# A gated attention and ternary feed-forward kernel: all five instruction streams re-ordered, weight and power work moved between VectorE, ScalarE and GpSimd

## The chip, the cores and the metric

The kernel runs on one core of one Trainium2 chip. The metric is the device time of one execution in microseconds, as the median of several runs. Five engines take part, each with its own stream of instructions that it works off in order: TensorE (PE), VectorE (DVE), ScalarE (ACT), GpSimd (POOL), and SyncE (SP), which issues most transfers. They meet only at semaphores, so an instruction that waits holds up everything behind it on its own engine.

## What is computed

For 16 sequences of 128 rows and 256 features, a cross-attention with a gate, then a feed-forward layer with ternary weights and 8-bit activations, with a gate. The reference, cut to what matters:

```python
def xattn(h, memory, mask):                       # 16 x 128 x 256
    scores = einsum('bsd,bmd->bsm', h, memory) / sqrt(256)
    attn = softmax(where(mask, scores, -1e30))
    return where(any(mask), einsum('bsm,bmd->bsd', attn, memory), 0)

def bitlinear158(x, w, b):
    xq = act_quant(rms_norm(x))                   # 127 levels by the row's largest |x|
    wq = weight_quant(w)                          # -1, 0, 1 times mean |w|
    return einsum('bsd,od->bso', xq, wq) + b

def ffn(x, w1, b1, ln_g, ln_b, w2, b2):           # 256 -> 1024 -> 256
    h = gelu(silu(bitlinear158(x, w1, b1)))
    return bitlinear158(layer_norm(h, ln_g, ln_b), w2, b2)

x = x + tanh(g_xattn) * xattn(layernorm(x), ctx, mask)
x = x + tanh(g_ffn) * ffn(layernorm(x), ...)
```

## The kernel before, in words

One tile is one sequence (128 rows on the partitions). Tiles go in batches of four, batch n being tiles 4n to 4n+3; behind the layer norm of the feed-forward part the last batch is cut in two (12, 13 and 14, 15; `BATCHES`). There is no loop in the program: the order on each engine is the written order of calls of small helpers, one list per engine, each helper with its waits on semaphores. The names below are those helpers.

**Front of a batch (attention and the first quantisation).** DVE takes mean and variance (`x_stats`, L915), POOL centres the rows (`centre_x`, L384) and computes 1/sqrt(variance) with a power (`powers_x`, L391, and three small operations about it). PE transposes x and ctx (`turn`, L717 and L719), ACT copies that from PSUM (`copy_xc`, L543), PE forms the scores (`scores`, L729 to L731), DVE their row maxima (`row_max`, L924), ACT the exponentials (`softmax`, L550); PE turns these (`turn_probs`, L735), ACT copies them (`copy_probs`, L557), PE reads out (`read_out`, L739), and DVE scales and adds to x (`gate`, L935 to L939, and `attended`, L949). Then `x1_stats` (L955, L959), `centre_x1` (L965), `row_max1` (L970), `levels1`, `quantise1` (L996) on DVE, `powers_x1` (L400 to L406: three small operations and a power) on POOL, `scales1` (L985 to L989) on DVE. PE turns the quantised rows (`turn_q1`, L744), DVE copies them (`copy_q1`, L1003).

**The first product.** The bias is added as a product: `inverse_parts` (POOL, L414 to L424, five small operations) splits the inverse scale of a row in three bf16 parts, PE turns them (`turn_inverse`, L750), DVE copies them (`copy_inverse`, L1009), and `inner` (PE) has for each half of 512 columns two products with the weight (L770) and one with the bias rows (L771). That third product contracts over `KB` = 16 rows, nine of which hold parts:

```python
for c in range(DC):
    pe.matmul(z, qT[:, t % RING, c, :], w1T[:, c, h * HALF:(h + 1) * HALF], start=(c == 0), stop=False)
last = pe.matmul(z, rT[:, t % RING, :], b1_rows[:, h * HALF:(h + 1) * HALF], start=False, stop=True)
```

PSUM holds the result of two tiles at a time (`ps_z`), so `inner` of a tile waits for `silu` two tiles before.

**The feed-forward part.** ACT: `silu` (L566), `gelu` with row sums (L571), `variance` (L585), `square` (L591). A change between exponential, silu and gelu costs ACT a table load (ACT_TABLE_LOAD). DVE: `mean` (L1014), `norm` (L1025), `norm2` (L1031), `row_max2` (L1036), `levels2`. POOL: `powers_h` and `powers_y` (two small operations and a power each, L439 to L443 and L456 to L460), `quantise2` (L449), `residual` (L433). The 16-bit result is turned by a transposing transfer on SP's queue (`turn_q2`, L298), for tiles 12 to 15 by PE and `copy_q2` (L779, L1058). PE forms the second product (`result`, L800 and L803), DVE finishes (`scales2`, L1051 and L1053, `finish`, L1066), SP stores. The buffers of this part are rings: 8 tiles for `hg` and `hy`, 4 for `q2`.

**Weights.** ACT sums absolute values (`abs_weights`, L528) and rounds (`round_weights`, L536); DVE clips the first weight (`clip_w1`, L1085), PE turns it, DVE copies it (`copy_w1`, L1092). DVE clips the second in three operations (`clip_w2`, L1098 and L1100), and SP turns it by two transposing transfers (`turn_w2`, L283).

## Time and profile before

| | us |
|---|---|
| median of 3 runs (lowest, highest) | 192.98 (192.09, 194.61) |
| the profiled execution | 190.24 |
| its span, first to last instruction | 188.2 |
| busy: PE, DVE, ACT, POOL | 118.4, 132.4, 112.3, 90.5 |
| mean granted clock of TensorE | 0.719 |

The profile is of one execution. A row of the timeline gives the start and the time taken, then engine, line of the kernel, operation, output and inputs, and the number of merged instructions; in square brackets stands how long the engine was idle before and what ended that. Buffer numbers are left out of names, so `c` is `c1` or `c2`. A granted clock of 1.00 is 2.4 GHz, one of 0.50 is 1.2 GHz.

### The profile page before, as it was taken

The numbers are of one execution on the slowest core, as the hardware profiler recorded it, in microseconds if no ns is written. First come the engines' busy times: TensorE is split into PE (matmuls) and PEld (weight loads), VectorE is DVE, ScalarE is ACT, GpSimd is POOL, SyncE is SP. The second block draws the span as 40 slices with busy tenths as digits, with TensorE's granted clock in tenths as the row PEclk, the third lists the DMA queues.
The fourth block names the chain that finished last, engine by engine and source line by source line (L and its number), as shares of the span: only waits on it lengthen the run. The fifth ranks groups of instructions, "written<-read, shape, count | busy, mean of one in ns | idle before, by whom it ended". The sixth has DMA issues, their size and how long they took to land.

```text
span 188.2 us, 1983 instructions
## 1 busy us (share of the span) xinstructions
PE 118.4 (63%) x534; PEld 65.0 (35%) x540; DVE 132.4 (70%) x272; ACT 112.3 (60%) x189; POOL 90.5 (48%) x163
## 2 busy tenths in 40 slices
PE   0059995397979721999989369810679505933093
PEld 0048773164534210168236132200313203512082
DVE  1407589829883899992355964899949899765954
ACT  2066993103789995268989902698955999122200
POOL 6294505673295569107202349005970049959340
PEclk9999999559999955555555858975555765585569
DMA  3993398000600000002900000000770007800113
GB/s 97 324 384 118 104 259 311 4 0 0 113 0 3 0 0 0 0 0 49 174 0 2 0 3 0 2 0 13 138 183 0 0 0 135 185 18 0 57 56 111
DMA packets 23420, 13.38 MB, mean 71 GB/s; under 512 B 15593, under 2 KB 22897, under 8 KB 23410
## 3 DMA queue, kind: packets, MB, share of 16 engines
q1 hardware_dynamic: 22960, 13.13, 25.9%
q10 hardware_dynamic: 450, 0.14, 0.5%
q8 instruction: 4, 0.07, 0.1%
q14 instruction: 6, 0.05, 0.1%
HBM read 7.48 MB, written 2.10 MB: 51 GB/s over the span
## 4 chain that ended last, share of the span: by engine, by line
POOL 23%; PE 23%; issue 21%; DVE 19%; DMA 4%; ACT 4%; SPq 4%; DVEq 0%; POOLq 0%; ACTq 0%
POOL q L449 8%; PE ps_z L770 5%; DMA x_all<-in_x_dram 4%; PE ps_z L771 3%; SPq L290 3%; ACT hg L571 2%; DVE q L996 2%; PE ps_f L739 2%; DVE amax L970 2%; PE ps_f L729 2%; DVE x_st L915 2%; POOL rstd_h L443 2%; DVE x_all L949 2%; POOL rrms L460 2%; PE ps_f L717 1%
## 5 line engine op out<-in xcount | busy, mean ns | idle before, releaser
L449 POOL TENSOR_SCALAR q<-hy,c 128x1024 f16<-128x1024 f32 x16 | 23.0, 1437 | 39.5 <-DVE c L1045 38.5
L800 PE MATMUL ps_o<-w2T,q2T 128*128 128x256 bf16 x56 | 12.5, 400 | 31.3 <-DMA q2T<-q 19.1
L566 ACT ACTIVATE hg<-ps_z,a 128x1024 f32<-128x1024 f32 x16 | 17.5, 1112 | 21.1 <-PE ps_z L771 21.0
L1025 DVE SCALAR_TENSOR_TENSOR hy<-hg,nmu,lng 128x1024 f32<-128x1024 f32 x16 | 26.4, 1692 | 0.4
L770 PE MATMUL ps_z<-w1T,qT 128*128 128x512 bf16 x58 | 22.6, 469 | 4.0 <-DVE rT L1009 1.0
L1031 DVE SCALAR_TENSOR_TENSOR hy<-hy,rstd_h,lnb 128x1024 f32<-128x1024 f32 x16 | 19.9, 1276 | 6.2 <-POOL rstd_h L443 6.2
L591 ACT ACTIVATE junk<-hy 128x1024 bf16<-128x1024 f32 x16 | 16.7, 1048 | 12.2 <-DVE hy L1031 12.1
L800 PEld LDWEIGHTS ps_o<-w2T,q2T 128*128 128x128 f16 x56 | 7.1, 137 | 35.4 <-DMA q2T<-q 19.7
L1036 DVE TENSOR_REDUCE amax<-hy 128x1 f32<-128x1024 f32 x16 | 18.7, 1207 | 0.0
L585 ACT ACTIVATE junk<-hg,nmu 128x1024 bf16<-128x1024 f32 x16 | 18.2, 1138 | 0.8 <-DVE nmu L1014 0.8
L571 ACT ACTIVATE hg<-hg 128x1024 f32<-128x1024 f32 x16 | 16.7, 1045 | 0.0
L800 PE MATMUL ps_f<-w2T,q2T 128*128 128x256 bf16 x72 | 15.1, 384 | 0.0
L771 PE MATMUL ps_z<-b_rows,rT 16*128 16x512 bf16 x32 | 14.9, 466 | 0.0
L543 ACT ACTIVATE xcT<-ps_f 128x512 f32<-128x512 f32 x12 | 6.8, 590 | 12.4 <-PE ps_f L719 12.4
L717 PE MATMUL ps_f<-ident,x_c 128*128 128x128 f32 x24 | 6.9, 385 | 11.2 <-POOL x_c L384 9.7
L433 POOL TENSOR_TENSOR x_all<-x_all,b2g 128x256 f32<-128x256 f32 x16 | 11.1, 727 | 0.0
L915 DVE BATCH_NORM_STATS2 x_st<-x_all 128x6 f32<-128x256 f32 x16 | 5.7, 413 | 6.7 <-DMA x_all<-in_x_dram 6.7
L800 PEld LDWEIGHTS ps_f<-w2T,q2T 128*128 128x128 f16 x72 | 8.8, 132 | 4.5 <-DMA q2T<-q 0.9
L400 POOL TENSOR_TENSOR ve<-m_mv,eps_g 128x4 f32<-128x4 f32 x4 | 1.2, 288 | 18.8 <-DVE m_mv L959 18.8
L949 DVE SCALAR_TENSOR_TENSOR x_all<-ps_f,rgate,x_all 128x256 f32<-128x256 f32 x12 | 5.1, 478 | 6.8 <-PE ps_f L739 6.7
L771 PEld LDWEIGHTS ps_z<-b_rows,rT 16*128 16x128 bf16 x32 | 3.0, 93 | 18.5 <-issue 18.5
L739 PE MATMUL ps_f<-ctx_all,probsT 128*128 128x256 f32 x24 | 7.7, 476 | 0.7 <-ACT probsT L557 0.7
(157 smaller groups left out, 273.0 us busy)
## 6 DMA issues: line engine op xcount, KB each, us to landing
hy<-in_L_ffn_w_dram SPq DMA_DIRECT2D x2, 1024.0 KB, 9.5
out_dram<-x_all SPq DMA_DIRECT2D x8, 256.0 KB, 2.3
x_all<-in_x_dram SPq DMA_DIRECT2D x3, 512.0 KB, 9.9
...
```

The costliest lines, as they stand in the source:

```text
L449: pool.tensor_scalar(q2[:, t % QR, :], hy[:, t % RING, :], c2[:, t:t + 1], MAGIC, ALU.mult, ALU.add)\
L566: act.activation(hg[:, t % RING, :], ps_z[:, 2 * zb:2 * zb + 2, :].rearrange("p b f -> p (b f)"), ACT.Silu, scale=a1[:, t:t + 1]).then_inc ...
L571: act.activation(hg[:, t % RING, :], hg[:, t % RING, :], ACT.Gelu, accum_out=sum_h[:, t:t + 1])\
L585: act.activation(scratch(s_sv, t + 1), hg[:, t % RING, :], ACT.Square, bias=nmu[:, t:t + 1], accum_out=sum_v[:, t:t + 1]).then_inc(s_sv, 1)
L591: act.activation(scratch(s_sy, t + 1), hy[:, t % RING, :], ACT.Square, accum_out=sum_y[:, t:t + 1]).then_inc(s_sy, 1)
L739: pe.matmul(ps_value(t), probsT[:, t % RING, :], ctx_all[:, t, :], start=True, stop=True).then_inc(s_pv, 1)
L770: pe.matmul(z, qT[:, t % RING, c, :], w1T[:, c, h * HALF:(h + 1) * HALF], start=(c == 0), stop=False)
L771: last = pe.matmul(z, rT[:, t % RING, :], b1_rows[:, h * HALF:(h + 1) * HALF], start=False, stop=True)
L800: last = pe.matmul(to, q2T[:, t % QR, k, :], w2T[:, k, :], start=(k == 0), stop=(t >= BY_PE and k == FC - 1))
L1025: dve.scalar_tensor_tensor(out=hy[:, t % RING, :], in0=hg[:, t % RING, :], scalar=nmu[:, t:t + 1], in1=lng[:, :], op0=ALU.add, op1=ALU.mul ...
L1031: dve.scalar_tensor_tensor(out=hy[:, t % RING, :], in0=hy[:, t % RING, :], scalar=rstd_h[:, t:t + 1], in1=lnb[:, :], op0=ALU.mult, op1=ALU ...
L1036: dve.tensor_reduce(amax2[:, t:t + 1], hy[:, t % RING, :], AX.X, ALU.max, apply_absolute_value=True)\
```

## The change

- **Order.** The lists of calls of all five engines are written anew.
- **Loads.** SP issues the first weight before everything else, then x of batch 0, the second weight, ctx of batch 0. The gates and the second bias come on SP's queue, before on ACT's. `store(0, 2)` stands ahead of `turn_q2(5)`; ctx of batch 3 stands behind `turn_w2`.
- **Powers.** Each chain on POOL is cut to its one power (`power_x`, `power_x1`, `power_h`, `power_y`). What stood before the power goes to DVE as one two-operation instruction: behind `x_stats` and `x1_stats`, and as `spread` and `mean_square`. The scale 1/16 goes into `centre_x`, the attention gate into `copy_probs`; `gate` loses one operation and is now `weight_rows`.
- **Second weight.** ACT's rounding and DVE's three clips are replaced by six operations on POOL (`ternary_w2`).
- **Centring of x1** for batches 2 and 3 goes from DVE to POOL.
- **Bias product.** `KB` is 128, so r_part, rT and b1_rows have 128 rows, all but nine of them zero. Two clearing operations go from POOL to DVE.

```diff
-KB = 16
+KB = P
...
-            load_x(0, 2, ld_xa)
-            load_ctx(0, 2, ld_ca)
-            load_x(2, 4, ld_xb)
-            load_ctx(2, 4, ld_cb)
-            sp.dma_start(w1_in, w1.rearrange("(k p) d -> p k d", p=P)).then_inc(ld_w1, 16)
-            sp.dma_start(w2_in, w2.rearrange("(k p) i -> p k i", p=P)).then_inc(ld_w2, 16)
+            load_w1()
+            load_x(0)
+            load_w2()
+            load_ctx(0)
+            load_x(1)
+            load_b2()
+            load_x(2)
+            load_x(3)
+            load_ctx(1)
+            load_gates()
...
-            for t in range(0, 8):
+            load_ctx(3)
+            for t in range(0, 5):
                 turn_q2(t)
             store(0, 2)
+            for t in range(5, 12):
+                turn_q2(t)
             store(2, 4)
...
-            def powers_x1(n):
-                pool.wait_ge(s_mmv, n + 1)
-                pool.tensor_tensor(ve1[:, cols(n)], m_mv[:, cols(n), 1], eps_g[:, :], ALU.add).then_inc(s_pool1, 1)
...
+            def power_x1(n):
+                pool.wait_ge(s_ve1, n + 1)
+                pool.tensor_tensor(f1[:, cols(n)], ve1[:, cols(n)], power_g[:, :], ALU.pow).then_inc(s_f1, 1)
...
+            def centre_x1(n):
+                pool.wait_ge(s_mnm, n + 1)
+                for t in tiles(n):
+                    last = pool.tensor_scalar(x1_c[:, t % RING, :], x_all[:, t, :], m_nm[:, t:t + 1], 1.0, ALU.add, ALU.mult)
+                last.then_inc(s_x1c[n], 1)
+
+            def ternary_w2():
+                pool.wait_ge(s_wunit, 2)
+                for h in range(2):
+                    pool.tensor_scalar(w2_in[:, h, :], w2_in[:, h, :], winv[:, 1:2], ROUND32, ALU.mult, ALU.add)\
+                        .then_inc(s_w2r, 1)
+                for h in range(2):
+                    pool.wait_ge(s_w2r, h + 1)
+                    pool.tensor_scalar(w2_in[:, h, :], w2_in[:, h, :], ROUND32 + 1.0, ROUND32 - 1.0, ALU.min, ALU.max)\
+                        .then_inc(s_w2r, 1)
+                for h in range(2):
+                    pool.wait_ge(s_w2r, h + 3)
+                    pool.tensor_scalar(w2_q[:, h, :], w2_in[:, h, :], -ROUND32, 1.0, ALU.add, ALU.mult).then_inc(s_w2q, 1)
...
+            def power_h(i):
+                a, b = BATCHES[i]
+                pool.wait_ge(s_vh, i + 1)
+                pool.tensor_tensor(rstd_h[:, a:b], ve_h[:, a:b], power_g[:, 0:b - a], ALU.pow).then_inc(s_rstdh, 1)
...
+            def spread(i):
+                a, b = BATCHES[i]
+                dve.wait_ge(s_sv, b)
+                dve.tensor_scalar(ve_h[:, a:b], sum_v[:, a:b], 1.0 / F, EPS, ALU.mult, ALU.add).then_inc(s_vh, 1)
...
-            def clip_w2():
-                dve.wait_ge(s_wround, 4)
...
```

The re-ordered lists show in the streams. On ACT, from the silu of the first batch to the gelu of the second, before (hg<-ps_z is `silu`, hg<-hg is `gelu`, junk<-hg `variance`, junk<-hy `square`, xcT `copy_xc`, probs `softmax`, probsT `copy_probs`):

```order
L571 ACTIVATE hg,sum_h<-hg 128x1024 x4
L566 ACTIVATE hg<-ps_z,a 128x1024 x2
L585 ACTIVATE junk,sum_v<-hg,nmu 128x1024 x4
L543 ACTIVATE xcT<-ps_f 128x512 x2
L571 ACTIVATE hg,sum_h<-hg 128x1024
L591 ACTIVATE junk,sum_y<-hy 128x1024 x2
L550 ACTIVATE probs,den<-ps_f,nbias,rs 128x128 x4
L557 ACTIVATE probsT<-ps_f 128x512
L566 ACTIVATE hg<-ps_z,a 128x1024 x4
```

And the same place of the change:

```order
L567 ACTIVATE hg<-ps_z,a 128x1024 x5
L572 ACTIVATE hg,sum_h<-hg 128x1024 x4
L543 ACTIVATE xcT<-ps_f 128x512 x2
L586 ACTIVATE junk,sum_v<-hg,nmu 128x1024 x2
L550 ACTIVATE probs,den<-ps_f,nbias,rstd 128x128 x4
L558 ACTIVATE probsT<-ps_f,tg 128x512
L567 ACTIVATE hg<-ps_z,a 128x1024 x6
L572 ACT_TABLE_LOAD
L572 ACTIVATE hg,sum_h<-hg 128x1024 x4
```

The exponentials of batch 3 now stand directly behind the variances of batch 0, and the gelus of batch 1 behind six silus; before, the gelus of batch 1 came first and the exponentials behind them.

On POOL, from the centring of batch 3 to the first quantisations of the second product, the change has this (x_c<-x_all is `centre_x1`, x_all is `residual`, f `power_x1`, rstd_h `power_h`, r_part and r_rest `inverse_parts`, q `quantise2`); before, the four `quantise2` of batch 0 stood directly behind `powers_h(0)`:

```order
L452 TENSOR_TENSOR rstd_h<-ve_h,power_g 128x4
L425 TENSOR_SCALAR x_c<-x_all,m_nm 128x256 x4
L447 TENSOR_TENSOR x_all<-x_all,b2g 128x256 x4
L399 TENSOR_TENSOR f<-ve,power_g 128x4
L447 TENSOR_TENSOR x_all<-x_all,b2g 128x256 x4
L452 TENSOR_TENSOR rstd_h<-ve_h,power_g 128x4
L412 TENSOR_TENSOR r_part<-inv_a,zero_g 128x4x3
L414 TENSOR_TENSOR r_rest<-inv_a,r_part 128x4
L416 TENSOR_TENSOR r_part<-r_rest,zero_g 128x4x3
L418 TENSOR_TENSOR r_rest<-r_rest,r_part 128x4
L420 TENSOR_TENSOR r_part<-r_rest,zero_g 128x4x3
L458 TENSOR_SCALAR q<-hy,c 128x1024 x4
```

The first rstd_h is that of batch 0, the second that of batch 1; the quantisations of batch 0 now wait behind it.

On DVE, the change has this behind the mean of batch 1 (nmu is `mean`, q<-x_c `quantise1`, the first L990 `norm`, qT `copy_q1`, ve_h `spread`, L1002 `norm2`, L1007 `row_max2`, rT `copy_inverse`):

```order
L979 TENSOR_SCALAR nmu<-sum_h 128x4
L961 TENSOR_SCALAR q<-x_c,c 128x256 x4
L990 SCALAR_TENSOR_TENSOR hy<-hg,nmu,lng 128x1024 x2
L968 TENSOR_SCALAR qT<-ps_f 128x1024
L990 SCALAR_TENSOR_TENSOR hy<-hg,nmu,lng 128x1024
L997 TENSOR_SCALAR ve_h<-sum_v 128x4
L990 SCALAR_TENSOR_TENSOR hy<-hg,nmu,lng 128x1024
L1002 SCALAR_TENSOR_TENSOR hy<-hy,rstd_h,lnb 128x1024 x3
L979 TENSOR_SCALAR nmu<-sum_h 128x4
L1002 SCALAR_TENSOR_TENSOR hy<-hy,rstd_h,lnb 128x1024
L1007 TENSOR_REDUCE amax<-hy 128x1
L974 COPY rT<-ps_f 128x512
```

Before, the attention of batch 3 (`gate`, `attended`, `x1_stats`, `centre_x1`, `row_max1`) stood behind this mean; now it stands ahead of it.

## Rows read from the trace of the kernel before

**Rows 1.** The page: what the transfers moved, in 40 equal slices of the span.

```profile
GB/s 97 324 384 118 104 259 311 4 0 0 113 0 3 0 0 0 0 0 49 174 0 2 0 3 0 2 0 13 138 183 0 0 0 135 185 18 0 57 56 111
```

**Rows 2.** Who waited for whom: us in total, times, longest.

```profile
POOL q L449 <- DVE c L1045: 38.5, 5, 12.6
...
DVE hy L1031 <- POOL rstd_h L443: 6.2, 4, 3.5
```

**Rows 3.** Timeline, the start: first transposes (PE), first weight (ACT).

```profile
9.67 0.66 PE L717 MATMUL ps_f<-ident,x_c 128*128 128x128 f32 x2 [9.67 <-POOL x_c L384]
...
11.21 1.06 ACT L528 ACTIVATE hg<-hy 128x1024 f32<-128x1024 f32 x1 [4.88 <-DMA hy<-in_L_ffn_w_dram]
```

**Rows 4.** Timeline of DVE.

```profile
20.44 0.69 DVE L924 TENSOR_REDUCE smax<-ps_f 128x4 f32<-128x512 f32 x1 [2.12 <-PE ps_f L731]
...
44.94 1.26 DVE L1098 TENSOR_SCALAR w_q<-hy 128x1024 bf16<-128x1024 f32 x2
46.24 0.70 DVE L1100 TENSOR_SCALAR w_q<-w_q 128x2048 bf16<-128x2048 bf16 x1
...
52.19 0.69 DVE L924 TENSOR_REDUCE smax<-ps_f 128x4 f32<-128x512 f32 x1 [0.80 <-PE ps_f L731]
...
76.02 2.48 DVE L1031 SCALAR_TENSOR_TENSOR hy<-hy,rstd_h,lnb 128x1024 f32<-128x1024 f32 x2 [0.46 <-POOL rstd_h L443]
...
93.42 0.17 DVE L1014 TENSOR_SCALAR nmu<-sum_h 128x4 f32<-128x4 f32 x1 [2.21 <-ACT hg L571]
93.63 2.48 DVE L1025 SCALAR_TENSOR_TENSOR hy<-hg,nmu,lng 128x1024 f32<-128x1024 f32 x2
...
129.19 8.27 DVE L1025 SCALAR_TENSOR_TENSOR hy<-hg,nmu,lng 128x1024 f32<-128x1024 f32 x4
```

**Rows 5.** Timeline of ACT.

```profile
65.20 0.18 ACT L571 ACTIVATION_READ_ACCUMULATOR hg<-hg 128x1 f32 x1
65.40 1.28 ACT L566 ACT_TABLE_LOAD   x1
66.69 2.12 ACT L566 ACTIVATE hg<-ps_z,a 128x1024 f32<-128x1024 f32 x2
...
69.83 1.14 ACT L585 ACTIVATE junk<-hg,nmu 128x1024 bf16<-128x1024 f32 x1
...
94.70 0.46 ACT L550 ACTIVATE probs<-ps_f,nbias,rs 128x128 f32<-128x128 f32 x1
```

**Rows 6.** Timeline of PE: inner products, read-out and results at both clocks.

```profile
60.35 0.59 PE L770 MATMUL ps_z<-w1T,qT 128*128 128x512 bf16 x2
60.88 0.38 PE L771 MATMUL ps_z<-b_rows,rT 16*128 16x512 bf16 x1
...
78.05 1.03 PE L770 MATMUL ps_z<-w1T,qT 128*128 128x512 bf16 x2
...
97.94 3.78 PE L739 MATMUL ps_f<-ctx_all,probsT 128*128 128x256 f32 x8 [0.69 <-ACT probsT L557]
...
101.52 1.92 PE L800 MATMUL ps_o<-w2T,q2T 128*128 128x256 bf16 x8
...
103.68 1.18 PE L800 MATMUL ps_o<-w2T,q2T 128*128 128x256 bf16 x8
```

**Rows 7.** Stretches: us; busy (instructions) of PE, PEld, DVE, ACT, POOL; clock; DMA.

```profile
93.40:185.70 92.30, 54.36 (x236) 26.84 (x236) 71.91 (x109) 54.89 (x90) 42.46 (x52) 0.63 0.19 43
96.60:107.30 10.70, 7.79 (x30) 4.94 (x28) 6.81 (x22) 9.98 (x16) 3.01 (x7) 0.65 0.00 1
```

**Rows 8.** Timeline of POOL.

```profile
85.92 4.75 POOL L449 TENSOR_SCALAR q<-hy,c 128x1024 f16<-128x1024 f32 x4 [9.93 <-DVE c L1045]
...
129.10 7.29 POOL L449 TENSOR_SCALAR q<-hy,c 128x1024 f16<-128x1024 f32 x4 [11.13 <-DVE c L1045]
```

**Rows 9.** Groups of instructions: mean ns of one behind the comma.

```profile
L770 PE MATMUL ps_z<-w1T,qT 128*128 128x512 bf16 x58 | 22.6, 469 | 4.0 <-DVE rT L1009 1.0 <-ACT hg L566 1.0 <-issue 1.0
L771 PE MATMUL ps_z<-b_rows,rT 16*128 16x512 bf16 x32 | 14.9, 466 | 0.0
```

633 lines of the change are left out of this document (285 added, 348 removed).

## The prediction, made before the changed kernel ran

> **What bounds the kernel now.** I read the list of waits first. No engine is busy throughout: DVE is at 132 of 188 us, and the time goes in handing work round. POOL waits 38.5 us, in five pieces, for DVE to release a quantisation, and DVE 6.2 us for the power behind the variance [rows 2]. The timelines then show three stretches. Up to the maxima of batch 2 at 52.19 [rows 4] the kernel works through loads and fronts. From there ACT's table functions lead: the gelus of batch 0 end at 65.4 [rows 5], `norm2(0)` starts at 76.02, and the mean of batch 1 is taken at 93.42 [rows 4]. From that mean to the last `finish` is the stretch 93.4 to 185.7, 92.3 us, in which DVE is busy 71.9 [rows 7]. In it lies the whole front of batch 3, whose exponentials run only at 94.70 [rows 5]. DVE's last third is thus 72 us of work with 20 us of gaps, and its start is set by ACT and PE.
>
> I follow the new order through three points: the maxima of batch 2, the mean of batch 1, the end.
>
> **Start: loads and weights, no gain and no loss.** The first weight now goes ahead of x, and 3.1 MB (two weights of 1.05, x and ctx of batch 0 at 0.52) must land before the first transposes. By the slices of 4.7 us at 97, 324 and 384 GB/s [rows 1], 2.0 MB have passed at 9.4 us and 3.1 MB at 12.4; a transfer is usable some 1.5 us later (before, the first weight completes 2.1 MB, which the slices put at 9.7, and it is used at 11.21 [rows 3]). So PE turns from 13.9, where it did from 9.67 [rows 3]. Four turns of 0.86 (1.3 for the pair of products on x, the same again on ctx, for two tiles, at the lower clock) and four scores of some 1.4 (an estimate: four such products and the mask's) lead to row maxima at about 22.1, before 20.44 [rows 4]: 1.7 late. Before, ACT's copies stood behind the absolute sums, so most of the later start is absorbed.
>
> The second weight leaves DVE, 1.26 + 0.70 us [rows 4], which stood in the way of batch 1: that pays the 1.7 back. On POOL it costs six operations of 1024 columns; the nearest row is the quantisation, four in 4.75 us [rows 8], so 1.19 each and 7.1 in all. They start when the weight's mean is known, about 27.4, and delay `power_x1(0)` to 35.6. Row maxima, `levels1` and `quantise1` of batch 0 keep DVE busy to about 36, so this is hidden, with little to spare. Where every one collides with DVE (7.29 us for four [rows 8], 1.82 each) it is 10.9 us, and DVE waits some 4 us. I take the first, since DVE works mostly from PSUM or with single inputs there, and keep 4 us for the range. Bias rows, gates and ctx of batch 3 come later on SP's queue, but by the same rate the gates land near 19.5, and their reader, `copy_probs(0)`, comes at 26.
>
> The bias product on 128 rows costs nothing in itself: 466 ns on 16 rows against 469 for the weight's on 128 [rows 9]. The 48 small operations that leave POOL come back as 26 on DVE of about 0.2 us, less four; nine of them, 1.8 us, lie behind the mean of batch 1. I thus put the maxima of batch 2 at 52.2, as before, within 3 us either way.
>
> **From there to the mean of batch 1: later by 11.6 us.** Exponentials, turning and copying of batch 2 take 3.9 us; then comes a table load of 1.28 and `silu(1)` 1.06 [rows 5], to 58.5. `inner(2)` to `inner(5)` follow at 1.7 each (half a tile is 0.53 + 0.32 without the overlap [rows 6]), and with the last silu and the four gelus (1.28 + 4 x 1.04 + 0.2) batch 0 is through gelu at 72.0, before 65.4. Two pairs of copies and two pairs of variances (1.2 + 2.3 twice) bring 78.9. The scores of batch 3 end at about 80, and `norm2(0)` starts at 82, before at 76.0. But now the exponentials of batch 3 run at 81, before at 94.70 [rows 5].
>
> PE then has `inner(6)` and `inner(7)` ahead of the turning of the probabilities. At the lower clock a tile is 3.0 us (1.03 for two of its six products, a half 1.5 [rows 6]), so 79.9 + 6.0 + 1.1 = 87.0; copied at 87.6; table load and two silus to 91.0; read-out 3.8 [rows 6] to 91.4. `inner(8)` to `inner(11)`: before, a read-out of 3.78 us ended at the lower clock, and two results later a row of eight products took 1.18 us instead of 1.92, the upper clock [rows 6]. So I take 1.7 each, to 98.2. The last silu, the table load and four gelus make 1.1 + 5.6, and the mean of batch 1 comes at 105.0, before at 93.4.
>
> **From the mean of batch 1 to the end: shorter by 22 us.** Of DVE's 71.9 us [rows 7] the attention of batch 3 now lies ahead of the mean: 6.8 us (stretch 96.6 to 107.3 [rows 7]). The small operations add 1.8. That leaves 66.9, in which the old collisions with POOL stay counted (below). Gaps: the work of three batches now stands side by side, so DVE finds a norm, a maximum or a finish nearly always. I count about 1 us where `norm2(4)` waits for `power_h(1)` and 2 for the last results. The quantisations of batch 0 slip behind `power_h(1)` and `inverse_parts(3)`, from 86 [rows 8] to past 110; their first reader is the ring of eight tiles, `norm(8)` some 16 us behind the mean, so DVE does not wait. `store(0, 2)` holds `turn_q2(5)` on SP until `finish(1)`; the result that needs it stands behind `finish(3)` anyway.
>
> Sum: 105.0 + 66.9 + 3 = 174.9 for the last `finish`, plus the 2.5 us that lie between it and the end before (185.7 and 188.2) = 177.4 of span. The profiled execution has 2.04 us about its span, which gives 179.4 against its 190.24. The median of the runs is 192.98, 1.44% above it; so I forecast **182.0** us.
>
> **Collisions with POOL.** Four norms alone go at 1.24 (2.48 for two), four beside `quantise2` in 8.27, 2.07 each [rows 4]; the four quantisations take 7.29 instead of 4.75 [rows 8]. A collision thus costs DVE 0.83 us. About eight of the sixteen collide in the stretch before, 6.4 us. In the new order the first four stand beside row maxima, the later ones beside both; I keep eight.
>
> The Trainium skill (SBUF — State Buffer, section "SBUF: two separate sides") says that such a pair of engines locks a shared port for whole instructions and the other fully blocks. By that a collision would cost a whole 1.19 us, not 0.83: in these rows 4 x 1.24 + 4 x 1.19 = 9.7 us would be needed, and 8.27 passed, so the trace shows most of it, not all. With all sixteen colliding the sum by that rule would be about 195.
>
> **Rivals.**
> - *The lower clock stays* (20%). Before, TensorE stays at it through `inner(6)` to the read-out although PE has little idle time. For: the same products stand there. Against: read-out stands ahead of four of the six inner products now. `inner(8)` to `inner(11)` then take 12.0 instead of 6.8, and the last results 1.9 instead of 1.2 a tile, some 3 us: 177.4 + 5.2 + 3 = 185.6 of span, 190.3 us on the median.
> - *The upper clock holds from the scores of batch 3 on* (17%). For: a third of the inner products changes from 16 to 128 rows, and the clock rose before behind 128-row work; but no row shows that this is the reason. It saves 2.6 us on `inner(6)` and `inner(7)` and 2.4 on turning and read-out: 172.4, or 176.9 us. With no collision left either (6.4) it is 170.4.
> - *All sixteen quantisations collide* (12%). Eight more at 0.83, 6.8 us: 184.2 of span, 188.9 us.
> - *Slower: the late second batch is not paid back* (13%). The place is ACT's queue, where six silus and a copy that waits for PE stand ahead of the gelus of batch 1. If the gaps of DVE only move, the stretch behind the mean stays 92.3 less 6.8, 85.5 us; 105.0 + 85.5 + 2.5 = 193.0 of span, 197.8 us. It is slower by 2% once that stretch is over 84.5 us. For: quantisation, transfer, result and finish still hand round between four engines, with POOL's queue fuller ahead of batch 0. Against: three batches stand side by side.
>
> **How the numbers follow.** The forecast has 38%; its own range is 176 to 188, from the 3 us of the start, the 4 us of the weight on POOL and the gaps. About 2% is what a measurement of this kernel can tell, so faster is below 189.1 and slower above 196.8. Faster: 36 of the forecast, 7 of the lower clock, 17 of the upper, 7 of the collisions: 67%. Within: 2, 12, 5 and 4: 23%. Slower: 1 of the lower clock and 9 of the last: 10%. The range 171 to 194 leaves out most of the slower rival and the end of the upper-clock case.
>
> **What would show it.** Right: row maxima of batch 2 near 52; exponentials of batch 3 near 81, the mean of batch 1 near 105 though `inner(6)` is early; behind it DVE with under 5 us of gaps over about 70. Wrong: `power_x1(0)` after 38 with DVE waiting on f, transposes later than 15, a gap of DVE behind `power_h` or `quantise2`, norms over 1.6 us on average, or a mean of batch 1 past 110.

## The result, and the profile after

| | before | after |
|---|---|---|
| median (lowest, highest), 4 runs each on one chip | 192.53 (189.70, 194.61) | 156.15 (154.16, 157.09) |
| the profiled execution, its span | 190.24, 188.2 | 155.36, 153.5 |
| busy: PE, DVE, ACT, POOL | 118.4, 132.4, 112.3, 90.5 | 95.3, 125.8, 107.7, 82.0 |
| mean granted clock of TensorE | 0.719 | 0.822 |

The ratio of the times is 0.811, with an interval from 0.785 to 0.836. The change makes the kernel 36 us faster. The forecast had been 182.0, its range 171 to 194: the side was right, the size far too small, and the measured time lies below the range. In the runs below, three of the four executions of the kernels with 16 or 64 rows lie well above their fastest (163 to 165 against 158.5 and 158.9), and those of the kernel with six pieces undone lie from 185 to 193, so their medians stand without an interval and the lowest times beside them.

The page of the kernel after, its busy times and its clock in 40 slices of 3.8 us (5 is 1.2 GHz, 9 is 2.4 GHz):

```profile
PE 95.3 (62%) x536; PEld 60.6 (39%) x540; DVE 125.8 (82%) x287; ACT 107.7 (70%) x185; POOL 82.0 (53%) x122
...
DVE  6055587998967948194999999799999999999993
...
PEclk9999999955999999559999655555699655569999
```

DVE is at nine tenths or more in nearly every slice of the last half. The work handed round has found its places: the kernel now ends when DVE's queue does. The points that the prediction followed, on DVE, in order of time (they answer to [rows 4]): row maxima of batch 2, mean of batch 0, first `norm2`, mean of batch 1, last `finish`.

```profile
45.84 0.69 DVE L889 TENSOR_REDUCE neg_max<-ps_f 128x4 f32<-128x512 f32 x1 [1.26 <-PE ps_f L714]
...
64.74 0.17 DVE L979 TENSOR_SCALAR nmu<-sum_h 128x4 f32<-128x4 f32 x1 [3.39 <-ACT hg L572]
...
73.22 1.28 DVE L1002 SCALAR_TENSOR_TENSOR hy<-hy,rstd_h,lnb 128x1024 f32<-128x1024 f32 x1 [1.14 <-POOL rstd_h L452]
...
90.96 0.14 DVE L979 TENSOR_SCALAR nmu<-sum_h 128x4 f32<-128x4 f32 x1
...
149.74 1.26 DVE L1044 SCALAR_TENSOR_TENSOR x_all<-ps_f,a,x_all 128x256 f32<-128x256 f32 x3
```

| | forecast | measured | miss |
|---|---|---|---|
| maxima of batch 2 | 52.2 | 45.84 | -6.4 |
| from there to the mean of batch 1 | 52.8 | 45.1 | -7.7 |
| from there to the end of the last `finish` | 69.9 | 60.0 | -9.9 |

Together that is -24.0, and the span is 153.5 instead of 177.4. The 2.5 us behind the last `finish` came as forecast. The mean of batch 1 shows no idle time in its row: DVE came to it late, from other work. Shortly ahead of it stands one small operation of `scales1(3)` on 128 x 4 numbers, which takes 2.42 us beside POOL's `residual`, and 0.17 where POOL stands still (46.74):

```profile
87.88 2.42 DVE L950 TENSOR_TENSOR nm<-amax,f 128x4 f32<-128x4 f32 x1
...
87.50 2.77 POOL L447 TENSOR_TENSOR x_all<-x_all,b2g 128x256 f32<-128x256 f32 x4
```

The stretches that answer to [rows 7], in the same columns (us; busy and instructions of PE, PEld, DVE, ACT, POOL; clock; DMA): PE's transposes and scores of batch 3 (from the second pair of tiles on); these with `inner(6)`, `inner(7)`, turning and read-out behind them; 20 us that hold the products up to tile 11; and the stretch behind the mean of batch 1.

```profile
65.30:71.10 5.80, 5.67 (x28) 4.84 (x30) 4.76 (x5) 5.80 (x11) 0.00 (x0) 0.69 0.00 0
65.30:78.05 12.75, 11.08 (x51) 7.84 (x53) 10.43 (x13) 12.22 (x24) 1.02 (x1) 0.86 0.00 1
66.00:86.00 20.00, 15.91 (x73) 9.23 (x73) 17.61 (x31) 18.03 (x28) 5.05 (x9) 0.93 0.00 1
...
91.00:151.00 60.00, 34.01 (x207) 19.58 (x208) 58.50 (x94) 45.54 (x78) 35.61 (x30) 0.70 0.34 79
```

Behind the mean DVE is busy 58.5 of 60.0 us, where it was 71.9 of 92.3. The groups `norm` and `norm2` before (L1025, L1031), then `norm`, `norm2` and `quantise2` after:

```profile
L1025 DVE SCALAR_TENSOR_TENSOR hy<-hg,nmu,lng 128x1024 f32<-128x1024 f32 x16 | 26.4, 1692 | 0.4
L1031 DVE SCALAR_TENSOR_TENSOR hy<-hy,rstd_h,lnb 128x1024 f32<-128x1024 f32 x16 | 19.9, 1276 | 6.2 <-POOL rstd_h L443 6.2
...
L990 DVE SCALAR_TENSOR_TENSOR hy<-hg,nmu,lng 128x1024 f32<-128x1024 f32 x16 | 19.7, 1274 | 0.1
L1002 DVE SCALAR_TENSOR_TENSOR hy<-hy,rstd_h,lnb 128x1024 f32<-128x1024 f32 x16 | 19.7, 1278 | 2.0 <-POOL rstd_h L452 2.0
...
L458 POOL TENSOR_SCALAR q<-hy,c 128x1024 f16<-128x1024 f32 x16 | 18.0, 1122 | 9.1 <-DVE c L1016 8.0
```

A norm now takes 1274 ns in the mean, the same as a `norm2`. In the kernel before, the same two groups had 1692 and 1276 ns: the sixteen norms cost 6.7 us more than they had to, 16 x 0.418. POOL's wait for a quantisation to be released fell from 38.5 us [rows 2] to 8.0. On PE, inner products at either clock, after (two of L753 and one of L754 are half a tile); then the starts of the next halves before (L770), which go with [rows 6]:

```profile
78.06 0.59 PE L753 MATMUL ps_z<-w1T,qT 128*128 128x512 bf16 x2 [0.52 <-ACT hg L567]
...
78.71 0.59 PE L753 MATMUL ps_z<-w1T,qT 128*128 128x512 bf16 x2
...
105.82 0.63 PE L754 MATMUL ps_z<-b_rows,rT 128*128 128x512 bf16 x1
...
107.10 0.63 PE L754 MATMUL ps_z<-b_rows,rT 128*128 128x512 bf16 x1
```

```profile
61.20 0.60 PE L770 MATMUL ps_z<-w1T,qT 128*128 128x512 bf16 x2
...
79.55 1.03 PE L770 MATMUL ps_z<-w1T,qT 128*128 128x512 bf16 x2
```

Durations of pipelined products overlap, so the starts have to be read: from 78.06 to 78.71 half a tile takes 0.65 us, a tile 1.29. Before it was 0.85 and 1.70 at the same clock (60.35 [rows 6] to 61.20). At the lower clock it is now 1.28 a half (105.82 to 107.10), before 1.50 (78.05 [rows 6] to 79.55).

### The profile page after: what moved, and what is told of

Same layout as the page of the kernel before. It is cut to its first block, busy times and chain, and to the rows that moved or that the text cites. A ratio compares the mean times of both kernels' runs of the same rounds, so it can differ in the third digit from the quotient of the medians.

```text
span 153.5 us, 1963 instructions
## 1 busy us (share of the span) xinstructions
PE 95.3 (62%) x536; PEld 60.6 (39%) x540; DVE 125.8 (82%) x287; ACT 107.7 (70%) x185; POOL 82.0 (53%) x122
## 4 chain that ended last, share of the span: by engine, by line
DVE 29%; issue 12%; POOL 7%; ACT 1%; PE 1%; DVEq 1%; POOLq 0%
DVE amax L1007 9%; DVE hy L1002 8%; POOL x_all L447 4%; DVE hy L990 3%; DVE x_all L1044 3%; POOL rstd_h L452 1%; POOL x_c L425 1%; DVE x_all L910 1%; DVE a L1031 1%; DVE m_st L916 1%; ACT probs L550 1%; DVE cl L1014 1%; PE ps_f L722 1%; POOL f L399 1%; DVE q2T L1036 1%
## 5 line engine op out<-in xcount | busy, mean ns | idle before, releaser
L753 PE MATMUL ps_z<-w1T,qT 128*128 128x512 bf16 x60 | 19.8, 409 | 5.2 <-ACT hg L567 3.8
L458 POOL TENSOR_SCALAR q<-hy,c 128x1024 f16<-128x1024 f32 x16 | 18.0, 1122 | 9.1 <-DVE c L1016 8.0
L1002 DVE SCALAR_TENSOR_TENSOR hy<-hy,rstd_h,lnb 128x1024 f32<-128x1024 f32 x16 | 19.7, 1278 | 2.0 <-POOL rstd_h L452 2.0
L990 DVE SCALAR_TENSOR_TENSOR hy<-hg,nmu,lng 128x1024 f32<-128x1024 f32 x16 | 19.7, 1274 | 0.1
L586 ACT ACTIVATE junk<-hg,nmu 128x1024 bf16<-128x1024 f32 x16 | 18.2, 1137 | 2.0 <-DVE nmu L979 2.0
L1007 DVE TENSOR_REDUCE amax<-hy 128x1 f32<-128x1024 f32 x16 | 18.6, 1207 | 0.0
L452 POOL TENSOR_TENSOR rstd_h<-ve_h,power_g 128x4 f32<-128x4 f32 (+1 forms) x5 | 7.3, 1467 | 20.2 <-DVE ve_h L997 20.2
L783 PE MATMUL ps_o<-w2T,q2T 128*128 128x256 bf16 x56 | 9.8, 333 | 10.0 <-DVE x_all L1044 8.1
L754 PE MATMUL ps_z<-b_rows,rT 128*128 128x512 bf16 x32 | 13.0, 405 | 0.0
L753 PEld LDWEIGHTS ps_z<-w1T,qT 128*128 128x128 bf16 x64 | 5.8, 102 | 14.0 <-ACT hg L567 5.7
L390 POOL TENSOR_SCALAR x_c<-x_all,x_nm 128x256 f32<-128x256 f32 x16 | 7.6, 478 | 6.1 <-DVE x_nm L884 4.9
L783 PE MATMUL ps_f<-w2T,q2T 128*128 128x256 bf16 x72 | 10.7, 304 | 0.1
L425 POOL TENSOR_SCALAR x_c<-x_all,m_nm 128x256 f32<-128x256 f32 x8 | 3.7, 478 | 9.7 <-DVE m_nm L923 9.7
```

What stands on the lines that cost most here:

```text
L458: pool.tensor_scalar(q2[:, t % QR, :], hy[:, t % RING, :], c2[:, t:t + 1], MAGIC, ALU.mult, ALU.add)\
L586: act.activation(scratch(s_sv, t + 1), hg[:, t % RING, :], ACT.Square, bias=nmu[:, t:t + 1], accum_out=sum_v[:, t:t + 1]).then_inc(s_sv, 1)
L783: last = pe.matmul(to, q2T[:, t % QR, k, :], w2T[:, k, :], start=(k == 0), stop=(t >= BY_PE and k == FC - 1))
L990: dve.scalar_tensor_tensor(out=hy[:, t % RING, :], in0=hg[:, t % RING, :], scalar=nmu[:, t:t + 1], in1=lng[:, :], op0=ALU.add, op1=ALU.mul ...
L1002: dve.scalar_tensor_tensor(out=hy[:, t % RING, :], in0=hy[:, t % RING, :], scalar=rstd_h[:, t:t + 1], in1=lnb[:, :], op0=ALU.mult, op1=ALU ...
L1007: dve.tensor_reduce(amax2[:, t:t + 1], hy[:, t % RING, :], AX.X, ALU.max, apply_absolute_value=True)\
```

## The experiments

The medians and lowest times of all the kernels, and from the one execution of each that was profiled the span and three points on DVE (us):

| kernel | median | lowest | span | maxima, batch 0 | maxima, batch 2 | mean, batch 1 |
|---|---|---|---|---|---|---|
| before | 192.53 | 189.70 | 188.2 | 20.44 | 52.19 | 93.42 |
| before, 128 rows | 185.26 | 184.18 | 182.2 | 20.82 | 51.79 | 89.31 |
| after | 156.15 | 154.16 | 153.5 | 19.51 | 45.84 | 90.96 |
| 16 rows | 163.44 | 158.51 | 161.9 | 19.18 | 46.09 | 99.15 |
| 64 rows | 163.37 | 158.89 | 161.3 | 18.87 | 45.61 | 98.55 |
| 16 rows, paired | 158.03 | 157.07 | 157.2 | 18.68 | 46.66 | 94.63 |
| x first | 158.58 | 156.68 | 156.6 | 22.02 | 48.30 | 92.88 |
| second weight on DVE | 153.75 | 152.58 | 150.7 | 18.19 | 43.47 | 88.04 |
| copy behind `attended` | 158.96 | 158.81 | 157.0 | 19.08 | 46.95 | 93.49 |
| quantisation beside norms | 160.25 | 159.31 | 157.5 | 19.33 | 45.68 | 90.81 |
| small operations on POOL | 159.74 | 157.96 | 157.9 | 18.76 | 45.95 | 91.32 |
| batch 3 late | 170.26 | 167.94 | 169.5 | 18.42 | 45.67 | 88.60 |
| six pieces undone | 189.32 | 185.20 | 187.1 | 22.27 | 50.78 | 100.23 |
| new tail | 160.30 | 159.15 | 158.4 | 19.48 | 45.34 | 90.55 |

The four times of the kernel after lie between 154.16 and 157.09 us. Three kernels have times within that range (x first, 16 rows paired, second weight on DVE), so the time alone does not tell them from it, and the rows decide. The rows have a spread too: in the kernels after that load the weight first, the maxima of batch 0 come anywhere from 18.2 to 19.5, though the edits lie almost wholly behind them.

**Rows of the bias product, alone.** The kernel before, with one constant changed.

```diff
-KB = 16
+KB = P
```

> The kernel before with the bias product alone on 128 rows (nothing else changed). Theory R, the rows decide: products follow each other at a shorter pitch (the changed kernel needs 1.29 us for an inner tile at the upper clock, the kernel before 1.71) and the upper clock holds where it fell before, so the stretch that ran at 0.51 from 66 to 103 us rises above 0.8; 178 to 185 us against 190 to 192. Theory O, the order decides: the granted clock stays near 0.72, the time within 2% of before, 188 to 192, since only the pitch of the inner products that ACT waits for is saved.

Measured 185.26 us (184.18 to 187.35), ratio 0.966, interval 0.954 to 0.978. That is just above what theory R expected (178 to 185), and clear of its rival. From 66 to 103 us the granted clock is 0.77, before 0.51; theory R had expected more than 0.8. Rows of zeros, which compute nothing, make the old kernel 3.4% faster.

**The same taken out of the kernel after.**

```diff
-KB = P
+KB = 16
```

> The changed kernel with the bias product back on 16 rows. Theory R: an inner tile goes back to 1.71 us or more, the clock falls below 0.78, the mean of batch 1 moves from 91.0 to 95 or later, span 159 to 165. Theory O: the clock stays at 0.80 or more, the mean of batch 1 moves by less than 3 us, span 154 to 157.

Measured 163.44 us (158.51 to 164.84). The profile of the kernel with 16 rows, PE at the inner products of tile 6 (from 73.96) and tile 8 (85.41, to 87.11):

```profile
73.96 1.03 PE L753 MATMUL ps_z<-w1T,qT 128*128 128x512 bf16 x2
74.93 0.60 PE L754 MATMUL ps_z<-b_rows,rT 16*128 16x512 bf16 x1
...
85.41 0.59 PE L753 MATMUL ps_z<-w1T,qT 128*128 128x512 bf16 x2
85.94 0.38 PE L754 MATMUL ps_z<-b_rows,rT 16*128 16x512 bf16 x1
...
87.11 0.60 PE L753 MATMUL ps_z<-w1T,qT 128*128 128x512 bf16 x2
```

The mean of batch 1 on DVE in it, then PE's stretch from the transposes of the second pair of tiles of batch 3 to the end of the read-out: first the part ahead of `inner(6)`, then the whole.

```profile
99.15 0.17 DVE L979 TENSOR_SCALAR nmu<-sum_h 128x4 f32<-128x4 f32 x1 [2.76 <-ACT hg L572]
```

```profile
66.90:73.95 7.05, 7.03 (x28) 5.69 (x28) 4.70 (x4) 7.03 (x12) 0.00 (x0) 0.50 0.00 0
66.90:85.40 18.50, 17.65 (x52) 9.96 (x53) 11.64 (x15) 13.09 (x24) 1.02 (x1) 0.50 0.00 0
```

Two things came back. A tile takes 1.70 us again (85.41 to 87.11). And TensorE stays at the lower level through the scores of batch 3, `inner(6)` and `inner(7)`, turning and read-out: the stretch takes 18.50 us at 0.50, where the like work took 12.75 at 0.86 with 128 rows. Up to the maxima of batch 2 nothing changed (46.09 against 45.84), and behind the mean of batch 1 nothing either (62.8 us to the end of the span, against 62.5). All of it lies between the two, 53.1 us instead of 45.1: 1.3 up to the mean of batch 0, 5.75 in that stretch, 0.8 behind it.

Only the first of the two is shown to come from the rows. The clock was at the lower level already in the 7 us ahead of `inner(6)`, which hold no bias product; in the kernel after it rose within the like work (0.69). And the lowest of the four times, 158.51 us, has a mean clock of 0.822, as theory O had it, where the profiled 163.75 us have 0.789. Between the lowest times the rows are worth 4.35 us, between the medians 7.3; why the clock rises so late here, no run settles.

**How many rows, and what about them is slow.** Two kernels beside the last one: 64 rows; and 16 rows with the two bias products of a tile one behind the other.

```diff
                 for h in range(2):
                     z = ps_z[:, 2 * z_buffer(t) + h, :]
                     for c in range(DC):
                         pe.matmul(z, qT[:, t % RING, c, :], w1T[...], start=(c == 0), stop=False)
+                for h in range(2):
+                    z = ps_z[:, 2 * z_buffer(t) + h, :]
                     last = pe.matmul(z, rT[:, t % RING, :], b1_rows[...], start=False, stop=True)
```

> The changed kernel with the bias product over 64 rows (55 of them zero) instead of 128. With 128 rows a tile of the inner product takes 1.29 us at the upper clock, with 16 rows 1.71, and the product behind the short one starts 0.05 us later too. Theory F (any product of other than the full 128 rows among full ones costs the longer pitch): a tile of 1.71, median 159 to 164, as with 16 rows. Theory P (the pitch grows with the rows that are missing): about 1.5 us a tile, median 157 to 160. Rival (half the rows suffice): 1.29 a tile, median 155 to 157.

> The changed kernel with the bias product over 16 rows, as before, but the two bias products of a tile one behind the other, behind its four products with the weight; so a tile changes twice between full and short products, not four times. Theory S (the change between the two shapes costs the time): a tile takes about 1.5 us at the upper clock instead of 1.71, median 157 to 160. Theory R (the short product itself is slow, wherever it stands): 1.71 a tile as in the run with 16 rows, median 159 to 164.

Measured 163.37 us (158.89 to 164.52) with 64 rows, and a tile of 1.70 us, as with 16: theory F.

```profile
84.80 0.59 PE L753 MATMUL ps_z<-w1T,qT 128*128 128x512 bf16 x2
...
86.50 0.61 PE L753 MATMUL ps_z<-w1T,qT 128*128 128x512 bf16 x2
```

Paired, 158.03 us (157.07 to 159.13), ratio 0.819, interval 0.813 to 0.825. By its tile it is theory S; the whole time does not tell, since the lowest time of the unpaired kernel with 16 rows is 158.51. PE in the paired kernel, then one of its weight loads (PEld), then the stretch from the transposes of batch 3 to the end of the read-out:

```profile
81.72 1.02 PE L753 MATMUL ps_z<-w1T,qT 128*128 128x512 bf16 x4 [0.52 <-ACT hg L567]
82.68 0.60 PE L756 MATMUL ps_z<-b_rows,rT 16*128 16x512 bf16 x2
83.21 1.04 PE L753 MATMUL ps_z<-w1T,qT 128*128 128x512 bf16 x4
```

```profile
82.67 0.11 PEld L756 LDWEIGHTS ps_z<-b_rows,rT 16*128 16x128 bf16 x2 [0.42 <-issue]
```

```profile
66.60:81.70 15.10, 13.71 (x52) 8.54 (x53) 11.34 (x15) 12.24 (x24) 1.02 (x1) 0.69 0.00 1
```

A tile takes 1.49 us (81.72 to 83.21), two changes of shape instead of four: 0.2 us for two of them, 0.1 each. The load's row tells where the time goes. The weights of the short product are loaded at 82.67, as the product itself starts. In the kernel after, the like load stands a product ahead, at 78.28 under the products that run from 78.06:

```profile
78.28 0.10 PEld L754 LDWEIGHTS ps_z<-b_rows,rT 128*128 128x128 bf16 x1
```

So a change of shape costs about as much as a weight load (0.1 us) that is no longer hidden; the next full product's load also starts with its product (86.25 and 86.26 in the kernel with 16 rows, unpaired). Why it is not taken ahead, the rows do not show. It is the change that costs, not the product. The clock of the paired kernel is in between (0.69 over the stretch), so 16 rows alone do not hold it down.

**x ahead of the weights.**

```diff
-            load_w1()
             load_x(0)
-            load_w2()
             load_ctx(0)
+            load_w1()
+            load_w2()
```

> The changed kernel with x and ctx of batch 0 loaded ahead of the two weights. By the prediction's step (the weight ahead of x costs 1.7 us at the row maxima of batch 0): these come at 18 to 19 instead of 19.5 and the time is 0 to 2 us shorter. By the rival, PE's first instruction now waits for the absolute sums of the first weight, so x early is of no use and a later weight delays all: maxima at 21 to 23, time 1 to 3 us longer.

Measured 158.58 us (156.68 to 158.88), ratio 0.826, interval 0.813 to 0.840. First absolute sum on ACT and first row maxima on DVE with x first:

```profile
10.72 1.06 ACT L528 ACTIVATE hg<-hy 128x1024 f32<-128x1024 f32 x1 [7.83 <-DMA hy<-in_L_ffn_w_dram]
...
22.02 0.69 DVE L889 TENSOR_REDUCE neg_max<-ps_f 128x4 f32<-128x512 f32 x1 [2.87 <-PE ps_f L714]
```

The same two in the kernel after, with the weight first:

```profile
6.07 1.06 ACT L528 ACTIVATE hg<-hy 128x1024 f32<-128x1024 f32 x1 [3.18 <-DMA hy<-in_L_ffn_w_dram]
...
19.51 0.69 DVE L889 TENSOR_REDUCE neg_max<-ps_f 128x4 f32<-128x512 f32 x1 [0.66 <-PE ps_f L714]
```

Four absolute sums stand ahead of the copies of batch 0 on ACT, so the weights are what the front waits for. The weight's early place is worth 2.5 us at the maxima of batch 0 and of batch 2, so the rival holds; the forecast had called it 1.7 us late. By the medians it is 2.4, but the ranges touch (156.68 against 157.09).

**The second weight off GpSimd again.** ACT rounds it ahead of the exponentials of batch 1, DVE clips it behind `x1_stats(1)`.

```diff
-            ternary_w2()
...
+            round_weights(1)
...
+            clip_w2()
```

> The changed kernel with the second weight rounded by ACT and clipped by DVE as before (the three clips behind x1_stats of batch 1), nothing of it on POOL. If DVE's work ahead of batch 1 comes through in full: the maxima of batch 1 and of batch 2 come 2.0 us later and so does all behind, 156 to 158 us of span 153.5 plus 2. If the centring of batch 0, which takes 2.7 us beside POOL instead of 1.1, gives 1.5 back: within 1 us of the changed kernel.

Measured 153.75 us (152.58 to 155.89), ratio 0.8015, interval 0.791 to 0.812: 2.4 us below the kernel after by the medians, 2.8 by the spans, though the ranges overlap. Neither side of the expectation had it below by more than 1 us. DVE centring batch 0, after (first row) and in this kernel:

```profile
28.91 2.69 DVE L929 TENSOR_SCALAR x_c<-x_all,m_mv 128x256 f32<-128x256 f32 x4
```

```profile
27.55 1.14 DVE L929 TENSOR_SCALAR x_c<-x_all,m_mv 128x256 f32<-128x256 f32 x4
```

Beside `ternary_w2` the four centrings take 2.69 us instead of 1.14, so 1.55 of the 1.96 us of clips that it takes from DVE (1.26 and 0.70 [rows 4]) come back at once. More than that is not shown. The maxima of batch 2 are 2.4 us earlier without it (43.47 against 45.84), but those of batch 0, which come before `ternary_w2` starts on POOL (24.44), are 1.3 earlier already; and the kernel with the new tail, below, which also has the second weight on DVE, takes the maxima of batch 2 at 45.34. This part of the change gains nothing that can be told from the spread, and may lose some.

**One copy on DVE.**

```diff
-            copy_inverse(0)
             attended(1)
+            copy_inverse(0)
```

> The changed kernel with copy_inverse(0) put behind attended(1) on DVE, as it stood before; nothing else. Theory (this one place gives most of the 6.4 us by which the maxima of batch 2 come earlier than forecast): PE's transposes of batch 2 wait for this copy, so they start at about 40.8 instead of 39.0 and the maxima of batch 2 come at 47.6 instead of 45.8; the 1.7 us stay to the end, median 157.5 to 158.5. Rival (the copy is not what the front waits for, or ACT absorbs it): maxima within 0.5 us of 45.8, median within 0.7 of the changed kernel's 156.15.

Measured 158.96 us (158.81 to 159.89), ratio 0.836, interval 0.829 to 0.842. The first transposes of batch 2 in this kernel:

```profile
40.09 0.41 PE L700 MATMUL ps_f<-ident,x_c 128*128 128x128 f32 x2 [1.50 <-DVE rT L974]
```

They wait 1.50 us for the copy, and start 1.1 us later than in the kernel after (39.01); the maxima of batch 2 are 1.1 late, not 1.7 (1.5, counted from the maxima of batch 0, which were 0.4 early). Yet the loss grows to 2.5 us at the mean of batch 1: from 66 to 86 us the clock is 0.78, against 0.93. So a short wait on PE went with a longer time at the lower clock; that it caused it, one trace does not show.

**Quantisation beside norms.** In the kernel after, `quantise2` of batches 0 and 1 runs beside row maxima. Here that of batch 1 is let go earlier.

```diff
             for t in range(5, 8):
                 row_max2(t)
+            levels2(1)
             mean_square(0)
             norm(8)
...
             scales2(0)
-            levels2(1)
```

> The changed kernel with levels2(1) moved ahead of norm(8) on DVE, so that quantise2 of batch 1 runs on GpSimd beside the norms of batch 2 and no longer beside row maxima. Theory (a quantisation beside a norm costs DVE 0.83 us, beside a row maximum nothing): the four quantisations take about 7.3 us instead of 4.75, the eight norms beside them 3.3 us more together, span 2.5 to 3.5 us longer, median 158.5 to 160. Rival (collisions are gone in the changed kernel for another reason, or cost nothing): quantisations still 4.75 for four, norms 1.22 to 1.27 each, median 155 to 156.5, since the quantised batch 1 is then ready ten us earlier.

Measured 160.25 us (159.31 to 161.06), ratio 0.843, interval 0.835 to 0.851. In the kernel after, `norm2` of batch 2 alone, then the quantisations of batch 1 and what DVE does beside them; then both in this kernel:

```profile
113.15 4.86 DVE L1002 SCALAR_TENSOR_TENSOR hy<-hy,rstd_h,lnb 128x1024 f32<-128x1024 f32 x4
...
118.55 4.57 DVE L1007 TENSOR_REDUCE amax<-hy 128x1 f32<-128x1024 f32 x4
...
118.73 4.75 POOL L458 TENSOR_SCALAR q<-hy,c 128x1024 f16<-128x1024 f32 x4 [5.83 <-DVE c L1016]
```

```profile
113.22 8.50 POOL L458 TENSOR_SCALAR q<-hy,c 128x1024 f16<-128x1024 f32 x4
...
113.36 7.36 DVE L1002 SCALAR_TENSOR_TENSOR hy<-hy,rstd_h,lnb 128x1024 f32<-128x1024 f32 x4
```

Beside row maxima neither engine loses anything: 4.75 us for four, as alone [rows 8]. Beside `norm2` DVE needs 7.36 instead of 4.86, and POOL 8.50 instead of 4.75. Only four instructions of the eight expected collided, since `power_h(2)` and `power_y(0)` stood ahead on POOL, and they were `norm2`; 0.63 us each, 2.5 together, where 3.3 had been expected of eight. The means of batches 3 and 4 come 2.9 us later (127.39 against 124.46) and the end 4.0; the last 1.1 us is not traced.

**The small operations back on GpSimd.**

```diff
-                pool.wait_ge(s_vh, i + 1)
+                pool.wait_ge(s_sv, b)
+                pool.tensor_tensor(ve_h[:, a:b], sum_v[:, a:b], over_f[:, 0:b - a], ALU.mult)...
+                pool.tensor_tensor(ve_h2[:, a:b], ve_h[:, a:b], eps_g[:, 0:b - a], ALU.add)...
                 pool.tensor_tensor(rstd_h[:, a:b], ve_h2[:, a:b], power_g[:, 0:b - a], ALU.pow)...
```

and the same for the powers of x1 and y; `spread` and `mean_square` are gone from DVE.

> The changed kernel with the small operations ahead of the powers of x1, h and y back on GpSimd as three and two operations each (32 of them), and DVE's 14 that replaced them gone; the order otherwise unchanged. Theory C (condensing matters): beside norms each small operation waits for DVE's instruction, 1.1 us instead of 0.2, so the powers of h come about 2 us later and DVE waits for them, median 158 to 161. Rival S (DVE is what bounds the last 60 us, and loses 14 operations of 0.16 us): 2 us shorter, median 153.5 to 155.5. In between, they cancel: 155.5 to 158.

Measured 159.74 us (157.96 to 160.39), ratio 0.836, interval 0.826 to 0.845. First and last of the chain of three for batch 2 on POOL, and what DVE waited for at batch 4:

```profile
109.09 1.09 POOL L467 TENSOR_TENSOR ve_h<-sum_v,over_f 128x4 f32<-128x4 f32 x1
...
111.46 1.92 POOL L471 TENSOR_TENSOR rstd_h<-ve_h,power_g 128x4 f32<-128x4 f32 x1
...
134.21 2.48 DVE L1019 SCALAR_TENSOR_TENSOR hy<-hy,rstd_h,lnb 128x1024 f32<-128x1024 f32 x2 [0.60 <-POOL rstd_h L471]
```

An operation on 128 x 4 numbers, 0.20 us alone, takes 1.1 beside a norm, and the power 1.9 instead of 1.0, about as if each waited for the DVE instruction that runs (a norm takes 1.2). Up to the means of batches 3 and 4 this costs only 0.5 us (124.92 against 124.46); the rest of the 4.4 us of span comes behind them, where quantisations and powers of four batches stand in POOL's queue (the quantisations from tile 9 on start at 139.18, against 136.70). Theory C holds, more by the tail than by the wait it named.

**The attention of batch 3 behind the gelus of batch 1.**

```diff
             copy_xc(15)
             ...
-            for t in range(12, 16):
-                softmax(t)
-            copy_probs(3)
             for t in range(6, 12):
                 silu(t)
             for t in range(4, 8):
                 gelu(t)
+            for t in range(12, 16):
+                softmax(t)
+            copy_probs(3)
```

and likewise `turn_probs` and `read_out` on PE behind `inner(11)`, and DVE's `weight_rows(3)` to `copy_q1(3)` behind `norm(5)`.

> The changed kernel with the attention of batch 3 put back behind the gelus of batch 1: on ACT its exponentials and copy_probs(3) behind gelu(7), on PE turning and read-out behind inner(11), on DVE everything from weight_rows(3) to copy_q1(3) behind norm(5); the calls of the other batches keep their order. Theory O (the gaps of DVE are filled because batch 3 is ahead of batch 1's mean): the mean of batch 1 comes at about 86.6, 4.4 us earlier, but 6.8 us of DVE's work and a wait of some 4 us for read-out and copy follow it; the end is 5 to 8 us later, median 161 to 164. Rival (the order at this place hardly matters, rows and powers do it): the end within 2 us, median 154 to 158.

Measured 170.26 us (167.94 to 172.55), ratio 0.885, interval 0.874 to 0.896. DVE in this kernel: the mean of batch 1, then the attention of batch 3 and its maxima:

```profile
88.60 0.17 DVE L979 TENSOR_SCALAR nmu<-sum_h 128x4 f32<-128x4 f32 x1 [5.23 <-ACT hg L572]
...
95.28 0.88 DVE L910 SCALAR_TENSOR_TENSOR x_all<-ps_f,rden,x_all 128x256 f32<-128x256 f32 x2 [3.12 <-PE ps_f L722]
...
101.69 1.22 DVE L934 TENSOR_REDUCE amax<-x_c 128x4 f32<-128x1024 f32 x1 [1.90 <-POOL x_c L425]
```

The mean comes 2.4 us earlier, and DVE then waits for ACT, PE and POOL in turn. From 71 to 111 us it is busy 24.6 of 40. In the kernel after, the exponentials run from 72.47, while DVE has the norms of batch 0 to do (73.22), and read-out and scales follow while it takes maxima. This piece of the order is the largest single one: 14.1 us by the medians, 13.8 by the lowest times, about twice what had been expected of it (5 to 8).

**All six together.** Rows, x first, the copy, the quantisation, the small operations and batch 3, each as above.

> The changed kernel with six pieces undone together, each as in its own run: x and ctx of batch 0 ahead of the weights, copy_inverse(0) behind attended(1), a bias product of 16 rows, three- and two-operation chains of powers on GpSimd, the attention of batch 3 behind the gelus of batch 1, levels2(1) ahead of the norms of batch 2. Alone they cost, by the medians against the changed kernel's 156.15: 2.4, 2.8, 7.3, 3.6, 14.1 and 4.1 us, 34.3 together. Theory A (the six pieces are the change's gain and lie behind one another on one path): 186 to 192, about the kernel before's 192.5. Rival (they overlap, what one makes late is waited for anyway): 174 to 184, and the rest of the gain lies in the parts of the order that no run undid.

Measured 189.32 us (185.20 to 192.91), before on the same chip 193.94 (189.51 to 194.96). By the medians the pieces add up to 34.3 us alone and are 33.2 together; by the lowest times, 34.3 and 31.0. So they overlap little, as theory A had it. What they leave out, 4.6 us to the kernel before, no run isolates.

**A new tail.** ACT copies the turned q2 of tiles 12 to 15, DVE's `finish(4)` to `finish(7)` stand behind `levels2(4)`; the second weight stays on DVE as above.

```diff
-            scales2(1)
-            finish(4)
             levels2(3)
-            for t in range(5, 8):
-                finish(t)
             row_max2(14)
             row_max2(15)
             levels2(4)
+            scales2(1)
+            for t in range(4, 8):
+                finish(t)
```

> The changed kernel with the second weight clipped on DVE (as in the run that took it off GpSimd), and a new tail: ACT, idle from 138 us on, copies the turned q2 of tiles 12 to 15 (four of 0.68 us on DVE), and finish(4) to finish(7) stand behind levels2(4). Theory D (DVE's queue sets the end): levels2(4) comes 1.8 us earlier and 2.6 us of copies are gone; median 151 to 152.5 against 153.75 without the new tail. Rival (the chain of quantisation, turning, copy and result sets the end, and result(8) now waits for a later finish(4)): same or up to 2 us slower, 153.5 to 156.

Measured 160.30 us (159.15 to 162.63), ratio 0.8275, interval 0.820 to 0.835: 6.6 us slower than without the new tail. PE at `result(8)` in this kernel:

```profile
143.66 1.87 PE L792 MATMUL ps_o<-w2T,q2T 128*128 128x256 bf16 x8 [5.49 <-DVE x_all L1047]
```

The rival had the wait right, and its size (up to 2 us) too small. `result(8)` needs the PSUM space that `finish(4)` frees; it waited 5.49 us, in the kernel after 1.30 (139.84), and all that stood behind it on PE came late. Of the 7.7 us of span that separate this kernel from the one with only the second weight moved, 2.5 stand already at the means of batches 3 and 4 (124.04 against 121.58), ahead of the new tail; 5.2 come behind them. Taking DVE's work out of the way is no gain where the moved instruction frees a buffer. The lowest median of the study is thus that of the kernel with the second weight on DVE, 153.75 us.

## Why the prediction was right or wrong

**What bounds the kernel: right.** The gaps of DVE behind the mean of batch 1 (20.4 us before, 1.5 after), and POOL's waits for a release, were what the new order removed. The run with batch 3 late shows it (14.1 us for that piece alone).

**Start: "no gain and no loss" was wrong by 6.4 us**, 2.6 of it at the maxima of batch 0 (19.51, forecast 22.1) and 3.8 from there to those of batch 2. Three terms failed. The weight's place was priced by the bytes that land ahead of x, and by PE; the row to read was ACT's, where the absolute sums of both weights stand ahead of the copies. Forecast against the kernel before, it lost 1.7 us; measured against the opposite order, it gains 2.5. The 22.1 us predicted for the maxima of batch 0 is, by chance, what that opposite order gives (22.02), and the terms named for it (13.9, four turns of 0.86, four scores of 1.4) add up to 22.9. The place of `copy_inverse(0)` got no term; it gives 1.1 to 1.5 us here and 2.5 further on. The second weight was taken as hidden on POOL and as 2.0 us of profit for DVE. "This is hidden, with little to spare" failed at a centring with one input in SBUF, which had been counted among what does not collide: 1.55 us of the profit went there. Of the 6.4 us the six pieces together account for 4.9 (50.78 against 45.84); the rest, perhaps the two inner tiles that no longer stand between the scores of batch 2, no run isolates.

**"The bias product on 128 rows costs nothing in itself": true, and the wrong question.** 466 against 469 ns [rows 9] are durations that overlap. The starts of [rows 6] had half of the answer: two products with the weight in 0.53 us (60.35 to 60.88), the short one in 0.32 (to 61.20), so the time is lost about the short product, not in the others. The 1.7 a tile that the prediction used rests on these starts; that 128 rows would change them was not asked. The Trainium skill (TensorE: Matmul & The Clock Gate, section "Step-by-step: what each phase is for") says that the next weights load while a product runs, and that the row count does not matter for a load. For the load's own duration the rows agree (0.09 with 16 rows, 0.10 with 128); that the load of a short product is not taken ahead is shown by the runs alone.

**From the maxima to the mean of batch 1: the tile and the clock were mis-sized.** The term that failed is "`inner(6)` and `inner(7)` at the lower clock, 3.0 a tile; 1.7 for the others". After, all six take 1.29 us a tile, and turning and read-out follow at the upper clock too. Of the 7.7 us, 0.9 come up to the mean of batch 0, 1.3 more up to the exponentials of batch 3 (72.47, forecast 81), and 5.3 from there to the end of the read-out (77.53, forecast 91.4). In the profile with 16 rows the same work did run at the lower clock, and 52.8 us forecast stand against 53.1; but the lowest time of that kernel is 5 us below the one profiled, so the agreement is partly luck. The tile is shown to follow from the rows; the clock is not. The rival "the upper clock holds" named the clock and guessed at the same cause, with a chance of 17%; its time was still too high, since it kept the 1.7.

**From the mean to the end: order right, price of the rest wrong.** "Under 5 us of gaps" came as 1.5, where 3 had been counted. The 6.4 us of collisions that were kept are all gone (the norms' mean fell from 1692 to 1274 ns). The prediction saw that the first quantisations would stand beside row maxima, and did not follow it for the others. What a collision costs was right in kind and somewhat high: 0.63 us for DVE in the run that brought four back, 0.83 forecast. By the rule of the Trainium skill (SBUF — State Buffer, section "SBUF: two separate sides") each would have cost DVE a whole quantisation, 1.19 us; this run shows about half of that, and the four pairs were through in 8.50 us where the rule gives 9.6 (4.86 + 4.75). The remaining 2.0 us (60.5 of work forecast without collisions, 58.5 measured) no run settles.

**Powers.** Counted as 1.8 us of added work for DVE and nothing gained. The measured worth is 3.6 us by the medians and 3.8 by the lowest times, since the small operations take 1.1 us each on POOL beside a norm.

**The rivals** of the slower side found nothing: no late second batch, and ACT's six silus behind the exponentials did not hold DVE up, which came to the mean of batch 1 with no idle time (90.96).
